# Turning the gate's tokens with DMAs instead of TensorE, and its logits as one group of matmuls

**Profile.** The page is one execution under the profiler, slowest core; times in us unless marked ns, Lnnn a source line. Parts: engine busy times, 40 slices in busy tenths (PEclk is TensorE's granted clock), DMA queues, the critical chain, the costliest instruction groups (busy, mean ns, idle before and its releaser), DMA issues.

```text
span 1812.7 us, 37423 instructions; the slowest of 8 cores (1790.8 to 1812.7 us)
## 1 busy us (share of the span) xinstructions
PE 1563.8 (86%) x15296; PEld 831.6 (46%) x15296; DVE 1132.0 (62%) x2288; ACT 1005.6 (55%) x1430; POOL 508.1 (28%) x890
## 2 busy tenths in 40 slices
PE   4899999999989999888998989988998999767634
PEld 2465656534645555434554645433553646322200
DVE  1565543787655667986654566886654576767645
ACT  3554657367756646365775736455684847146522
POOL 1144040403103064701303063630403044630012
PEclk9999999999999999999999999999999999889855
DMA  7999992535558698933648598953657588757998
GB/s 201 225 139 140 163 188 49 157 107 167 168 161 252 207 304 288 300 133 94 210 143 251 201 279 297 271 188 118 169 175 211 201 265 313 286 207 264 353 280 331
DMA packets 103563, 383.22 MB, mean 211 GB/s; under 512 B 8976, under 2 KB 28464, under 8 KB 90208
## 3 DMA queue, kind: packets, MB, share of 16 engines
q1 hardware_dynamic: 66688, 282.09, 48.2%
q0 software_dynamic: 34256, 89.31, 22.2%
q10 hardware_dynamic: 2448, 9.44, 1.3%
HBM read 281.19 MB, written 148.90 MB: 237 GB/s over the span
## 4 chain that ended last, share of the span: by engine, by line
PE 63%; DMA 16%; DVE 10%; issue 4%; ACT 3%; POOL 2%; SPq 2%; DVEq 0%; POOLq 0%; ACTq 0%
PE X L1176 12%; PE X L1125 11%; PE S L1163 10%; PE X L1199 8%; PE X L1241 7%; DMA xTb<-xT 4%; PE X L1263 4%; DMA rpl<-rp_scratch 4%; DMA rp_scratch<-rpn 3%; PE S L1251 3%; DVE pTn L1339 3%; PE X L1136 2%; PE X L1148 2%; PE X L1221 1%; DMA xw<-x 1%
## 5 line engine op out<-in xcount | busy, mean ns | idle before, releaser
L1499 ACT ACTIVATE pr<-S 128x1024 bf16<-128x1024 f32 (+2 forms) x640 | 564.6, 904 | 339.0 <-PE S L1163 335.0
L1176 PE MATMUL X<-vS,pr 128*128 128x129 bf16 x4352 | 363.3, 220 | 25.3 <-DVE pTn L1339 23.9
L1176 PEld LDWEIGHTS X<-vS,pr 128*128 128x128 bf16 x4352 | 286.4, 98 | 151.3 <-DVE pTn L1339 43.9
L1163 PE MATMUL S<-qT,kT 128*128 128x512 bf16 (+3 forms) x1280 | 340.4, 348 | 4.0 <-ACT pr L1499 2.0
L1551 ACT CAST rpn<-X 128x512 bf16<-128x512 f32 x283 | 164.1, 592 | 142.7 <-PE X L1263 117.5
L1199 PE MATMUL X<-w_o,atT 128*128 128x512 bf16 x992 | 231.1, 381 | 5.0 <-ACT rpn L1551 1.7
L1125 PE MATMUL X<-xTb,w_q 128*128 128x512 bf16 x864 | 207.5, 388 | 11.6 <-DVE atT L1348 8.8
L1533 ACT CAST gq<-X 128x512 bf16<-128x512 f32 x264 | 150.7, 587 | 106.8 <-PE X L1241 86.1
L1423 DVE CAST gq<-X 128x512 bf16<-128x512 f32 x248 | 167.8, 690 | 41.9 <-PE X L1241 17.2
L1303 DVE SCALAR_TENSOR_TENSOR qT<-X,bq_s,pe_s 128x512 bf16<-128x512 f32 x116 | 87.0, 750 | 134.8 <-PE X L1125 134.4
L1263 PE MATMUL X<-w2s,inr 128*128 128x512 bf16 x384 | 136.4, 382 | 22.3 <-ACT rpn L1551 6.7
(11 more groups left out here) (129 smaller groups left out, 1943.1 us busy)
## 6 DMA issues: line engine op xcount, KB each, us to landing
rp_scratch<-rpn SPq DMA_DIRECT2D x64, 1024.0 KB, 6.4
rpe<-rp_scratch SPq DMA_DIRECT2D x56, 1024.0 KB, 11.1
xw<-x SPq DMA_DIRECT2D x64, 512.0 KB, 9.8
w1s<-cw SPq DMA_DIRECT2D x32, 1024.0 KB, 6.1
x_scratch<-xw POOLq DMA_DIRECT2D x60, 512.0 KB, 8.3
x2f<-x_scratch SPq DMA_DIRECT2D x52, 512.0 KB, 7.9
w2s<-cw SPq DMA_DIRECT2D x48, 512.0 KB, 4.5
y<-x2f POOLq DMA_DIRECT2D x48, 512.0 KB, 9.3
```

Source lines behind the costliest of these rows:

```text
L1163: i = hold(e.matmul(S[sl][:, col: col + w], kT[slot][:, (kc % 4) * 128: (kc % 4) * 128 + 128], qT[(8 * n + h) % 9][:, q0: 512], start=True ...
L1176: i = hold(e.matmul(PV[sub // 2][:, c0: c0 + 129], pr[step % 3][:, col + sub * 128 - q0: col + sub * 128 - q0 + 128], vS[slot][:, (kc % 4) ...
L1499: hold(e.activation(out=pr[step % 3][:, 0: width], in_=S[step % 2][:, 0: width], func=AF.Exp, bias=-CSHIFT, scale=SCALE), last).then_inc(s ...
```

**Timings so far.**

| | before |
|---|---|
| median of 3 runs | 1820.17 us (1813.89 to 1820.79) |
| the profiled execution | 1814.35 us |
| span of its slowest core (the others 1790.8 to 1811.3) | 1812.7 us |
| TensorE busy | 1563.8 us (86%) |
| VectorE busy | 1132.0 us (62%) |
| ScalarE busy | 1005.6 us (55%) |
| GpSimd busy | 508.1 us (28%) |
| moved by DMA | 383.22 MB, mean 211 GB/s |

**Task.**

```python
def attn(x, Wq, bq, Wkv, bkv, Wo):          # 8 query heads, one key/value head, 128 wide, causal
    ...
    return out @ Wo

def ffn(x, Wc, bc, W1, b1, W2, b2):         # 32 experts x 4 sets, expert size 32
    grouped = x.reshape(b, s // 32, 32, d)  # groups of 32 tokens
    logits = einsum('bntd,des->bntes', grouped, Wc) + bc
    logits = logits + linspace(0.0, 1e-06, 32).reshape(-1, 1, 1)      # tie
    perm = (logits == max(logits, axis=-3, keepdims=True))            # one token per group and expert
    permuted = einsum('bntd,bntes->bnesd', grouped, perm)
    inner = relu(einsum('bnesd,esdf->bnesf', permuted, W1) + b1)
    result_permuted = einsum('bnesf,esdf->bnesd', inner, W2) + b2
    return einsum('bnesd,bntes->bntd', result_permuted, perm)

x = layernorm(x + attn(x, ...))             # x: 32 x 2048 x 1024
x = layernorm(x + ffn(x, ...))
```

**Change tried.** Each normed tile of `x2b` (128 tokens x 1024) is turned by one transposing DMA, issued by SyncE, into its columns of a single `x2T` of 8 x 512 (8 KB per partition in place of 4 KB). The units `gate_turn` of TensorE, VectorE and ScalarE go. The logits are one group of eight matmuls in one PSUM bank, and VectorE adds bias and tie in one pass where it took two. In the plan the gate of a block is two units (logits, permutation) in place of eleven, over the same stretch of the block. The scratch that holds the descriptors of GpSimd's DMAs is set to 8 KB, and the SBUF tensors begin at 9 KB in place of 17 KB.

```diff
@@ class Plan
+        self.when_reached([("x2b", n, t4)], lambda: self.turn_x2(n, t4))
...
-        def turn(c):
-            b = self.bank()
-            fr = self.free[b]
-            self.pe(("gt", n, c), "gated", 512, fr, ("x2b", n, 3))
-            eng = self.copies(("x2T", n, c), 0.62, 0.45, self.x2T_free[c % 4], ("gt", n, c))
-            self.unit("gate_turn", n, c, b, fr, self.x2T_free[c % 4], eng)
-            self.free[b] = ("x2T", n, c)
...
+        def logits():
+            b = self.bank()
+            self.unit("logits", n, b, self.free[b])
+            self.pe(("lg", n), "gated", 4096, ("w_c",), self.free[b], *[("x2T", n, t4) for t4 in range(4)])
+            self.x2T_free = ("lg", n)
+            self.on("dve", ("lgs", n), "v_copy", 0.72, ("pmT", n - 1), ("lg", n))
...
-        units = []
-        for part in range(2):
-            units += [(lambda c=part * 4 + ci: turn(c), lambda: [("x2b", n, 3)]) for ci in range(4)]
-            units.append((lambda part=part: logits(part), lambda part=part: [("x2T", n, 4 * part + 3)]))
-        return units + [(perm, lambda: [("pmT", n)])]
+        return [(logits, lambda: [("x2T", n, t4) for t4 in range(4)]), (perm, lambda: [("pmT", n)])]
+
+    def turn_x2(self, n, t4):
+        self.unit("turn_x2", n, t4, self.x2T_free)
+        self.dma("sync", ("x2T", n, t4), f"d_tr{t4}", 524288, self.x2T_free, ("x2b", n, t4))
...
-            self.chain["GATE"] += spread([(lambda: ("x2b", n - 1, 3) in self.at, pre, go) for go, pre in self.gate_units(n - 1)],
+            self.chain["GATE"] += spread([(lambda: all(("x2T", n - 1, t4) in self.at for t4 in range(4)), pre, go) for go, pre in self.gate_units(n - 1)],
@@ build_nc
-    nc = bass.Bass("TRN2", target_bir_lowering=False)
+    nc = bass.Bass("TRN2", target_bir_lowering=False, dynamic_dma_scratch_size=8 * KB)
...
-    o = [17 * KB]
+    o = [9 * KB]
...
-    x2T = [sb(f"x2T{i}", 512, BF16) for i in range(4)]
+    x2T = sb("x2T", CH * 512, BF16)
@@ sync_program
+        def turn_x2(n, t4, x2T_free):
+            tl = (n - BATCHES[BATCH[n]][0]) * 4 + t4
+            early, last = due(passed, x2T_free, ("x2b", n, t4))
+            for s, v in early:
+                e.wait_ge(s, v)
+            hold(e.dma_start_transpose(out=view(x2T, t4 * 128, (512, CH), (1, 128)), in_=x2b[:, tl * 1024: tl * 1024 + 1024]),
+                 last).then_inc(sem[f"d_tr{t4}"], 16)
@@ tensor_program (gate_turn goes here and in vector_program and scalar_program)
+        def logits(n, b, fr):
+            early, last = due(passed, ("w_c",), fr, *[("x2T", n, t4) for t4 in range(4)])
...
+            for c in range(CH):
+                i = e.matmul(bank(b), w_c[:, c * 128: c * 128 + 128], x2T[:, c * 512: c * 512 + 512], start=(c == 0),
+                             stop=(c == CH - 1))
@@ vector_program
+            hold(e.scalar_tensor_tensor(view(lg, 0, (32, 16), (1, 32)), view(bank(b), 0, (32, 16), (1, 32)), bc,
+                                        view(tie, 0, (0, 16), (1, 32)), ALU.add, ALU.add), last).then_inc(sem["v_copy"], 1)
```

More of the change, by code:

```diff
@@ L87, in __init__ @@
         self.rpn_free, self.w2_free = [None] * 3, [None] * 2
-        self.x2T_free = [None] * 4
+        self.x2T_free = None
         self.done, self.block = 0.0, 0
@@ L393, in gate_units @@
         lb = n - BATCHES[bt][0]
-        def turn(c):
+        def logits():
             b = self.bank()
-            fr = self.free[b]
-            self.pe(("gt", n, c), "gated", 512, fr, ("x2b", n, 3))
-            eng = self.copies(("x2T", n, c), 0.62, 0.45, self.x2T_free[c % 4], ("gt", n, c))
-            self.unit("gate_turn", n, c, b, fr, self.x2T_free[c % 4], eng)
-            self.free[b] = ("x2T", n, c)
-        def logits(part):
-            b = self.bank()
[L405 to L413, removed]
+            self.unit("logits", n, b, self.free[b])
+            self.pe(("lg", n), "gated", 4096, ("w_c",), self.free[b], *[("x2T", n, t4) for t4 in range(4)])
+            self.x2T_free = ("lg", n)
+            self.on("dve", ("lgs", n), "v_copy", 0.72, ("pmT", n - 1), ("lg", n))
+            self.free[b] = ("lgs", n)
+            self.on("dve", ("gm", n), "v_gate", 0.72, ("lgs", n))
+            self.on("dve", ("pmT", n), "v_gate", 0.72, ("gm", n))
         def perm():
@@ L423, in perm @@
                 eng = "dve"
-                before = [self.x2T_free[0] if lb == 3 else ("ga", bt - 1, 7, 3, 1)]
+                before = [self.x2T_free if lb == 3 else ("ga", bt - 1, 7, 3, 1)]
                 for t4 in range(4):
@@ L456, in gather @@
             if (c, k, pair) == (7, K - 1, 1):
-                self.x2T_free = [("ga", s, 7, 3, 1)] * 4
+                self.x2T_free = ("ga", s, 7, 3, 1)
                 self.pr_free[0] = self.pr_free[1] = ("ga", s, 7, 3, 1)
@@ L926, in operand @@
             return pmd[tt]
-        return pr[(tt - 8) // 2][:, tt % 2 * 512: tt % 2 * 512 + 512] if tt < 12 else x2T[tt - 12]
+        return pr[(tt - 8) // 2][:, tt % 2 * 512: tt % 2 * 512 + 512] if tt < 12 else x2T[:, (tt - 12) * 512: (tt - 12) * 512 + 512]
     def w2_buf(s, rr):
@@ L1009, in load_x2f @@
             hold(e.dma_start(out=x2l[i], in_=dx2[sq, t16 * 128: t16 * 128 + 128, :]), last).then_inc(sem[f"d_x2f{i}"], 16)
-        mine = dict(load_wo=load_wo, load_cb=load_cb, load_x=load_x, load_pe=load_pe, load_w1=load_w1, load_w2=load_w2,
+        def turn_x2(n, t4, x2T_free):
[5 more added lines that the diff above has]
+                 last).then_inc(sem[f"d_tr{t4}"], 16)
+        mine = dict(turn_x2=turn_x2, load_wo=load_wo, load_cb=load_cb, load_x=load_x, load_pe=load_pe, load_w1=load_w1, load_w2=load_w2,
                     store_rp=store_rp, load_rpe=load_rpe, load_x2f=load_x2f)
@@ L1202, in wo @@
             i.then_inc(sem["projected"], 1)
[L1204 to L1221, removed]
+        def logits(n, b, fr):
+            early, last = due(passed, ("w_c",), fr, *[("x2T", n, t4) for t4 in range(4)])
+            for s, v in early:
+                e.wait_ge(s, v)
+            for c in range(CH):
+                i = e.matmul(bank(b), w_c[:, c * 128: c * 128 + 128], x2T[:, c * 512: c * 512 + 512], start=(c == 0),
+                             stop=(c == CH - 1))
+                if c == 0:
+                    hold(i, last)
             i.then_inc(sem["gated"], 1)
@@ L1283, in scatter @@
             i.then_inc(sem["returned"], 1)
-        mine = dict(q=q, k=k, v=v, scores=scores, pv=pv, t=t, wo=wo, gate_turn=gate_turn, logits=logits, perm=perm,
+        mine = dict(q=q, k=k, v=v, scores=scores, pv=pv, t=t, wo=wo, logits=logits, perm=perm,
                     gather=gather, expert=expert, e2=e2, scatter=scatter)
@@ L1366, in wo, with logits @@
             half_stats(xw[t4], t4, half, ("w", n, t4), ("res", n, t4, half), None if half else stat_free)
[L1368 to L1371, removed]
+        def logits(n, b, fr):
+            early, last = due(passed, ("c", "bc"), ("c", "tie"), ("pmT", n - 1) if n else None, ("lg", n))
             for s, v in early:
                 e.wait_ge(s, v)
[L1374 to L1388, removed]
+            hold(e.scalar_tensor_tensor(view(lg, 0, (32, 16), (1, 32)), view(bank(b), 0, (32, 16), (1, 32)), bc,
+                                        view(tie, 0, (0, 16), (1, 32)), ALU.add, ALU.add), last).then_inc(sem["v_copy"], 1)
+            early, last = due(passed, ("lgs", n))
             hold(e.tensor_reduce(gm, view(lg, 0, (32, 16), (1, 32)), AX.X, ALU.max), last).then_inc(sem["v_gate"], 1)
@@ L1454, in scatter @@
             half_stats(buf, 4 + tt % 2, dh, ("s", s, tt), ("add", s, tt, dh), None if dh else stat_free)
-        mine = dict(q=q, k=k, v=v, scores=scores, norm=norm, t=t, wo=wo, gate_turn=gate_turn, logits=logits, perm=perm,
+        mine = dict(q=q, k=k, v=v, scores=scores, norm=norm, t=t, wo=wo, logits=logits, perm=perm,
                     gather_out=gather_out, relu=relu, e2=e2, scatter=scatter)
@@ L1508, in t @@
             hold(e.copy(atT[:, h * 512: h * 512 + 512], bank(b).bitcast(BF16)[:, 0:512]), last).then_inc(sem["a_copy"], 1)
[L1510 to L1516, removed]
         def perm(n, b, fr, before, eng):
@@ L1562, in scatter @@
             hold(e.dma_start(out=dy[sq, t16 * 128: t16 * 128 + 128, :], in_=buf), last).then_inc(sem["d_y_last"], 16)
-        mine = dict(first_casts=first_casts, cast_wo=cast_wo, cast_cb=cast_cb, scores=scores, t=t, gate_turn=gate_turn,
+        mine = dict(first_casts=first_casts, cast_wo=cast_wo, cast_cb=cast_cb, scores=scores, t=t,
                     perm=perm, gather_out=gather_out, relu=relu, e2=e2, scatter=scatter)
```

**Predicted.** TensorE was taken to set the pace while attention runs. Its 21 us gain, little from the freed copies, and perhaps 3 us more in the tail were netted to 20 us less: 1800 us, range 1778 to 1843 us.

**Outcome.** Change in run time: +1.2%.

The change made the kernel slower: 1841.53 us (median of 4 runs, 1840.59 to 1844.77) against 1818.7 us before (median of 4 runs), a ratio of 1.0121 with a 95% interval of 1.0084 to 1.0158. The profiled execution's slowest core, the same core as before, took 1838.9 us (before 1812.7).

The account below looks back on a forecast made before the run.

Parts of the forecast that it names:

- That the time between norming and logits hides the landing: Before the tail, logits come a good part of a block after norming, hiding the landing of the transposing DMAs.
- 52 us of a DMA system with room left: Over the program, 64 transposing DMAs, 16.8 MB, at about 3.1 us a MB, cost 52 us of spare DMA capacity.
- The gain of 21 us from 34 us of TensorE: During attention, removing 512 transposes frees 34 us of TensorE; its 63% of the chain makes that 21 us.
- the copies of ScalarE and VectorE: Beside TensorE's gain, removed copies free 40 us of ScalarE and 25 us of VectorE, but give little time.
- The strongest way to the other side: 256-byte pieces hold the DMA engines, expert loads and stores land late, TensorE waits: about 1850 us; slower by over 0.5%: 0.27.
- The tail's 3 us: In the last block's gate, nothing hides the DMA's landing that replaces transposes and copies: perhaps 3 us more.

**Why the prediction was wrong.**

The forecast was 1800 us, 20 us faster; measured were 1841.5, about 23 slower than the kernel before. That the time lies just inside the stated range, 1778 to 1843, says nothing for the reasoning: the sum went the other way.

**The main cause.** In the first blocks (of 512 tokens each) the DMAs that turn the tokens share the 16 DMA engines with GpSimd's queue, which casts the expert weights to bf16, and their many small packets land late. A turning DMA is 1,056 such packets. While block 0's were under way, one of them passed for each packet of the casting queue (1,896 against 1,897 from 110 to 160 us; those of the casting had 3.7 KB on average from 110 to 130 us), so each DMA needed some 66 turns on each engine, and one landed in 62.1 us, where 3.1 is the best. The logits stand in TensorE's fixed order, and TensorE stood still for 32.6 us before those of block 0 and 11.65 us before those of block 1. The first of these waits is on all eight cores. The second is on two, and there the packets did not pass one for one (961 against 31 from 215 to 225 us): that the turning DMAs were late is shown for it, by what mechanism is not. By block 2 the kernel was 41.5 us behind. The same 256 KB copied in rows of 2 KB, in the same place of the queue (the tokens not turned), took 1793.6 us, 1.2% less than the kernel before; copied in 256-byte pieces, it took 1830.6 (a single run), and TensorE stood 31.4 and 9.8 us in the same places. With the first four blocks turned on TensorE again, among them all that meet the casting, the time was back at 1816.0 us, 0.2% under that of the kernel before.

**That the time between norming and logits hides the landing** is the step that failed. It held for blocks 2 to 14: TensorE has no wait on their turned tokens. In block 0 the last tile began to be written at 107.7 us and TensorE came to the logits at 134.1: 26 us of room, against SyncE's issues of 13 and 29 us and a further 14 us to the landing.

**52 us of a DMA system with room left** was a price by bytes, at the mean of the span. It was wrong three times. By the queue's share the new DMAs took some 119 us of the engines (54.0% of 1838.9 us less 48.2% of 1812.7; an estimate), not 52. The windows of the kernel before show a DMA share of 1.00 to 1.04 from 84 to 152 us; the mean hid it. And in the full system of block 0 the landing was set by turns, not bytes: 0.20 MB of turned tokens passed in 20 us, 820 packets against 821. The Trainium skill, "DMA: Bandwidth & Descriptors", section "Queues, rings and completion order", says that a DMA engine goes round the queues that have work at the granularity of a packet. For block 0 the trace agrees, in that equal numbers pass (820 to 821); for block 1 it does not (961 to 31).

**The gain of 21 us from 34 us of TensorE** was right in size where nothing waited. From block 3 to block 15 the kernel after was 16 us faster than before, and the copies in rows of 2 KB, with all the turning off TensorE, gained 21.2 us over the whole (1814.8 to 1793.6). What part of it the copies of ScalarE and VectorE have, taken as next to nothing, no run separates. With the first four blocks turned on TensorE the stretch from block 3 to block 15 was only 8 us faster than in the kernel before; why is open.

**The strongest way to the other side** (the 256-byte packets make the expert loads and stores land late, 1850 us) named the right property and a time near the measured one, but the wrong victim. TensorE's waits on the expert loads `rpe` hardly moved, 35.9 us before (27.9 + 8.0) and 38.6 after (32.3 + 6.3). It waited for the turned tokens themselves.

**The tail's 3 us** held: from the last normed tile to the end 245.8 us before and 248.3 after, though TensorE stood 18.0 us before block 15's logits. Turning that block on TensorE too, on top of the first four, gave 6.0 us (1816.0 to 1810.1), with intervals that overlap. There the delay is of another kind; SyncE's timeline:

```profile
1589.82 2.44 SPq L992 DMA_DIRECT2D rpe<-rp_scratch  x3
...
1592.31 6.40 SPq L1008 DMA_TRANSPOSE x2T<-x2b  x1
```

The last turning DMA was issued behind three loads of 1 MB in its own queue; copies in rows of 2 KB left TensorE standing 16.0 us there too.

**The halved descriptor space** cost nothing: alone it ran at a ratio of 1.0003 (0.9977 to 1.003).

**What to carry to other kernels.**

Price a new DMA by its packets in the stretch where it will run, not by its bytes at the mean share: here, with another queue keeping the engines at 1.0, each small packet of block 0 waited for about one large one, and a transfer of a thousand packets landed tens of microseconds late. Before work is moved to a DMA, look for the block in which its consumer has the least room, here the first, during the one-time casting. When one stall is taken away, expect it at the next block that meets the same traffic: undo enough of the change to leave that stretch. Whether later logits in the first blocks, or an earlier casting, would have hidden the landing was not tried.

**What the runs showed of the hardware.**

For TensorE the turning cost little beyond its packet size: turned or plainly copied, 256-byte pieces gave nearly the same waits (32.6 and 31.4 us before block 0's logits). On the DMA engines and on SyncE the turning did cost more: SyncE's queue took 54.0% of the engines' span against 51.1%, and an issue 1.47 us at the median against 0.61. The Trainium skill, "Advanced Engine Details and Errata", section "X-Bar Transpose (TRN2)", calls transposing DMAs as fast as regular ones. The trace agrees nearly for plain DMAs of the same pieces (3.1 us to landing at best, against 2.9), but not, beside the casting, for those of 2 KB rows (42.4 us at the median against 11.4).

A queue under pressure also holds its issuing engine: a turning DMA's issue took SyncE 1.47 us at the median and 29.2 at the longest, and the next DMA in its order was issued after it. Plain copies of 256-byte pieces held it for up to 26.5 us, those of 2 KB rows for 3.0.

A stand of TensorE was paid for a second time: the granted clock was 1.00 before it and 0.50 at its end, the lower of the two levels (1.2 and 2.4 GHz), and the eight matmuls of the logits after it took 3.60 us; with the copies in rows of 2 KB, without that stand, they took 1.89.
